# Layer norm written by one tensor_scalar per token tile, in place of a centring and a scaling of both tiles

## The edit

`ln` no longer writes the centred rows. `scale` writes `(X - mean) * rstd` from X by one tensor_scalar per token tile, with mean and rstd as per-partition scalars. `outscale`, the scaling at the end of layer 0, is likewise two tensor_scalar in place of one tensor_tensor. The step orders, PSUM banks and turns of all engines are others too; only the end of the first slot's list is shown here.

```diff
 # outscale
-                    dve.tensor_tensor(X[s][:, :, :], XN[s][:, :, :], RSTD[s][:, 0:2, None].to_broadcast([P, 2, D]), ALU.mult)\
-                       .then_inc(x_ready[s], 1)
+                    for t in range(2):
+                        ins = dve.tensor_scalar(X[s][:, t, :], XN[s][:, t, :], RSTD[s][:, t:t + 1], None, ALU.mult)
+                    ins.then_inc(x_ready[s], 1)
 # ln
                     dve.tensor_scalar(VAR[s][:, part], MV[s][:, part, 1], EPS_OF[4], None, ALU.add).then_inc(moments[s], 1)
-                    centred[s, i] = own_later(dve.tensor_tensor(
-                        XN[s][:, part, :], X[s][:, part, :], MV[s][:, part, 0:1].to_broadcast([P, n, D]), ALU.subtract))
 # scale
                     dve.wait_ge(rstd_ready[s], 2 + LN_NO[blk] + i)
-
-                    dve.wait_ge(dve_done, centred[s, i])
-                    part = slice(i, i + 1) if blk == "3" else slice(0, 2)
-                    n = part.stop - part.start
-                    dve.tensor_tensor(XN[s][:, part, :], XN[s][:, part, :], RSTD[s][:, part, None].to_broadcast([P, n, D]),
-                                      ALU.mult).then_inc(x_ready[s], 1)
+                    for t in (i,) if blk == "3" else (0, 1):
+                        ins = dve.tensor_scalar(XN[s][:, t, :], X[s][:, t, :], MV[s][:, t, 0:1], RSTD[s][:, t:t + 1],
+                                                ALU.subtract, ALU.mult)
+                    ins.then_inc(x_ready[s], 1)
 # ORDER, the end of slot 0's list
-    "N.3.3 T.3.5@5 residual.F.0 T.3.6@2 T.3.7@6 PV3.3.2@3 PV3.3.3@2 OUT3.3.0@6 OUT3.3.1@5 ln.3.0 ln.3.1 "
-    "scale.3.0 scale.3.1 store.3.0 store.3.1 ",
+    "T.3.5@1 N.3.3 T.3.6@7 T.3.7@6 PV3.3.2@4 PV3.3.3@7 OUT3.3.0@4 ln.3.0 OUT3.3.1@0 scale.3.0 ln.3.1 scale.3.1 "
+    "store.3.0 store.3.1 ",
...
```

More of the change, by code:

```diff
@@ L141 @@
     "sp": [
-        0, 3, 3, 3, 2, 2, 1, 3, 1, 1, 1, 1,
+        1, 2, 1, 1, 1, 2, 1, 2, 2, 4, 1, 1, 1, 1,
     ],
     "gp": [
-        1, 1, 1, 1, 3, 2, 3, 1, 1, 3, 3, 1, 3, 3, 1, 1, 1, 1, 2, 1, 1, 1, 1, 2, 1, 1, 1, 1, 2, 1, 1, 1, 1, 4,
-        2, 2,
+        1, 1, 1, 1, 2, 2, 5, 4, 3, 1, 3, 3, 1, 2, 3, 1, 1, 1, 1, 1, 1, 2, 3, 1, 1, 1, 1, 5, 2, 2,
     ],
     "act": [
-        1, 1, 3, 1, 2, 1, 1, 1, 1, 1, 1, 1, 1, 3, 2, 1, 1, 1, 2, 3, 4, 2, 1, 1, 1, 2, 3, 3, 1, 2, 4, 1, 3, 5,
-        1, 1, 5, 2, 4, 1, 1, 3, 5, 1, 2, 1, 1, 1, 2, 1, 2, 1, 5, 1, 2, 1, 2, 2, 2, 3, 1, 1, 1, 17,
+        1, 1, 3, 1, 2, 1, 1, 1, 1, 2, 1, 2, 1, 1, 3, 2, 2, 3, 4, 2, 1, 1, 1, 3, 3, 2, 1, 2, 4, 1, 3, 4, 1, 1,
+        1, 1, 4, 2, 4, 1, 1, 3, 3, 1, 5, 2, 1, 1, 2, 1, 7, 1, 2, 1, 1, 2, 2, 3, 1, 2, 1, 16,
     ],
     "dve": [
-        2, 1, 2, 1, 1, 2, 4, 2, 3, 1, 1, 1, 4, 2, 1, 1, 1, 5, 1, 1, 4, 1, 1, 2, 1, 2, 1, 1, 4, 1, 3, 1, 1, 3,
-        2, 2, 2, 1, 1, 2, 4, 5, 7, 1, 1, 8, 1, 3, 3, 2, 1, 1, 1, 3,
+        3, 1, 2, 3, 4, 2, 2, 1, 1, 1, 6, 3, 1, 5, 1, 1, 4, 1, 1, 2, 1, 2, 1, 1, 4, 1, 3, 1, 1, 3, 2, 2, 2, 1,
+        1, 2, 4, 5, 6, 1, 2, 9, 1, 1, 1, 1, 3, 1, 1, 5,
     ],
     "pe": [
[3 rows of a table removed]
[3 rows of a table added]
     ],
@@ L818, in _ @@
             count = [0]
-            centred, products_done = {}, {}
+            products_done = {}
             def own(ins):
```

## The computation

```python
def rms(x, g, eps): return x * rsqrt(mean(x * x, -1) + eps) * g
def ln(x, eps=1e-5): m = mean(x, -1); return (x - m) * rsqrt(mean((x - m) ** 2, -1) + eps)
# layer 0: softmax attention over ctx, heads of 16
x = rms(x + attn(rms(x) @ Wq, rms(ctx) @ Wk, rms(ctx) @ Wv) @ Wo)
# layer 1: each token sees the context rows within 1 of idx[token]; weights relu(scores)^2 / their sum
x = x + near_attn(rms(x) @ Wq.T, rms(ctx) @ Wk.T, rms(ctx) @ Wv.T, idx) @ Wo.T
# layer 2
x = ln(x + causal_attn(x @ w_qkv.T) @ w_sa_out.T) * g1 + b1      # block "S"
x = ln(x + attn(x @ wq.T, ctx @ wk.T, ctx @ wv.T) @ w_ca_out.T) * g2 + b2   # block "C"
x = ln(x + relu(x @ w_ff1.T + b_ff1) @ w_ff2.T + b_ff2) * g3 + b3     # block "F"
# layer 3: heads of 64
x = ln(x + attn(x @ W_Q, ctx @ W_K, ctx @ W_V) @ W_O)            # block "3"
```

## Baseline

| | |
|---|---|
| time, median of 3 runs | 246.11 us (244.19 to 247.66) |
| the profiled execution | 246.75 us, span of its slowest core 245.0 us |
| spans of the cores | 240.3 to 245.0 us |
| TensorE matmul busy | 215.3 us (88%) |
| VectorE busy | 155.4 us (63%), 291 instructions |
| ScalarE, GpSimd busy | 101.6 us (41%), 75.2 us (31%) |
| chain that ended last, by engine | PE 60%, DVE 17%, DMA 8%, issue 5%, POOL 4%, ACT 3% |

### Its profile

One profiled execution on the slowest core, in us unless ns is written; L12 is line 12 of the kernel. 1 busy time (PEld: TensorE's weight loads), 2 busy tenths in 40 slices (PEclk: granted clock), 3 DMA queues, 4 the chain that ended last, 5 costly groups with the idle time before them and its releaser, 6 DMA issues.

```text
span 245.0 us, 4761 instructions; the slowest of 8 cores (240.3 to 245.0 us)
## 1 busy us (share of the span) xinstructions
PE 215.3 (88%) x1893; PEld 162.6 (66%) x1893; DVE 155.4 (63%) x291; ACT 101.6 (41%) x207; POOL 75.2 (31%) x141
## 2 busy tenths in 40 slices
PE   2799899989989998877977969997999989999992
PEld 0776556876556565655763858875888868788581
DVE  5215664869996996566887890037477880598534
ACT  6743567416420105535436112605247316555700
POOL 5111410544000113436621048001107279036511
PEclk9999999999999999999999997999999999999997
DMA  5999277195154004667404000000000000000002
GB/s 131 279 291 369 102 161 249 50 320 191 44 169 177 0 21 58 98 65 70 162 3 171 4 0 0 3 0 3 0 1 3 0 0 0 3 0 3 0 0 88
DMA packets 26192, 20.13 MB, mean 82 GB/s; under 512 B 20734, under 2 KB 23146, under 8 KB 24890
## 3 DMA queue, kind: packets, MB, share of 16 engines
q1 hardware_dynamic: 25450, 16.67, 25.4%
q0 software_dynamic: 576, 3.15, 4.0%
q10 hardware_dynamic: 144, 0.01, 0.0%
HBM read 16.73 MB, written 3.09 MB: 81 GB/s over the span
## 4 chain that ended last, share of the span: by engine, by line
PE 60%; DVE 17%; DMA 8%; issue 5%; POOL 4%; ACT 3%; SPq 1%; POOLq 0%; DVEq 0%
PE PS L1023 37%; DVE MX L890 6%; PE PS L1218 3%; DMA U<-scratch,ROW 3%; PE PS L1248 3%; DMA scratch<-WIDE 3%; PE PS L1203 3%; PE PS L1079 3%; POOL RSTD L584 2%; PE PS L1262 2%; PE PS L1271 2%; DMA W<-wall 2%; DVE XN L1005 2%; DVE BN L991 2%; PE PS L1197 1%
## 5 line engine op out<-in xcount | busy, mean ns | idle before, releaser
L890 DVE TENSOR_REDUCE MX<-PS 128x8 f32<-128x960 f32 (+2 forms) x32 | 32.1, 1050 | 15.3 <-PE PS L1165 10.5
L1023 PE MATMUL PS<-XT,W 128*128 128x256 f32 x144 | 35.6, 402 | 1.4 <-issue 1.2
L1023 PE MATMUL PS<-W,XT 128*128 128x256 f32 (+1 forms) x128 | 34.9, 413 | 2.1 <-ACT XT L705 0.7
L1023 PEld LDWEIGHTS PS<-XT,W 128*128 128x128 f32 x144 | 28.1, 201 | 6.6 <-issue 2.5
L1023 PEld LDWEIGHTS PS<-W,XT 128*128 128x128 f32 x128 | 23.2, 190 | 9.7 <-issue 4.6
L1023 PE MATMUL PS<-W,WIDE 128*128 128x256 f32 x128 | 28.9, 382 | 0.7 <-ACT WIDE L742 0.7
L1023 PEld LDWEIGHTS PS<-W,WIDE 128*128 128x128 f32 x128 | 23.9, 190 | 4.6 <-ACT WIDE L742 1.2
L584 POOL TENSOR_TENSOR RSTD<-VAR,NHALF 128x2 f32<-128x2 f32 (+1 forms) x10 | 9.2, 920 | 48.8 <-DVE VAR L995 48.8
L626 POOL TENSOR_TENSOR U<-U,REC 128x480 f32<-128x480 f32 x16 | 15.8, 1014 | 24.8 <-DVE REC L942 24.8
L606 POOL CAST MXB<-MX 128x16 bf16<-128x16 f32 x12 | 2.7, 227 | 55.7 <-DVE MX L890 55.7
L1248 PE MATMUL PS<-U 32*120 32x256 f32 (+2 forms) x256 | 16.3, 366 | 2.9 <-DVE MX L890 1.2
(11 more groups left out here) (160 smaller groups left out, 379.0 us busy)
## 6 DMA issues: line engine op xcount, KB each, us to landing
W<-wall SPq DMA_DIRECT2D x9, 1024.0 KB, 8.8
scratch<-WIDE SPq DMA_DIRECT2D x6, 240.0 KB, 4.3
W<-wall SPq DMA_DIRECT2D x4, 256.0 KB, 6.9
ROW<-rows SPq DMA_DIRECT2D x1, 1024.0 KB, 12.6
X<-x SPq DMA_DIRECT2D x2, 256.0 KB, 5.0
scratch<-WIDE SPq DMA_DIRECT2D x2, 256.0 KB, 3.5
VS<-scratch SPq DMA_DIRECT2D x4, 128.0 KB, 3.6
out<-XN SPq DMA_DIRECT2D x4, 128.0 KB, 2.5
```

Source lines behind the costliest of these rows:

```text
L890: dve.tensor_reduce(dst, src, AX.X, ALU.max, negate=True).then_inc(d_empty[s], 1)
L1023: ins = pe.matmul(out, lhs[k], rhs[k], start=(k == 0), stop=(k == len(lhs) - 1))
```

## Timing with the edit

The edit cost 1.6% of the run time.

The changed kernel takes 250.57 us (median of 10 runs, 247.78 to 251.34) against 246.59 us (10 runs, 244.19 to 247.66): ratio 1.0158, 95% interval 1.0113 to 1.0202. It is slower by 1.6%, where 243.6 us was forecast. In the times of the experiments further down, slow runs (one die's cores slowed together, or over 1.5% above the fastest run of the same kernel) are left out.

What follows compares the result with a forecast made beforehand. TensorE, busy 88% of the span, was taken as the bound, with gains only in its idle time. Terms 0.9 + 0.1 + 0.6 + 1.3 = 2.9 us, taken down to 2.5, gave 243.6 us, between 239.5 and 247.5.

Steps and rivals of the forecast that it cites:

- the new orders counted as nothing: Step orders of all engines: set at no gain or loss in the sum, with a wide margin.
- The way in which the time would end on the other side: Before TensorE's transposes: new orders add three waits of 1.6 us, ending at 251 us; slower by over 2%, chance 0.10.
- Delay by other work: Scalings of both tiles: 1.2 us of their time is delay by other work, half expected back, 0.6 us.
- the forecast 9: VectorE in all: loses about 9 us of work.
- the 1.3 us that the sum put on a freer VectorE: Wherever VectorE's reductions hold TensorE: some 15% of the 9 us VectorE loses reaches the end, estimated 1.3 us.
- the 0.9 us: Six scaling pairs and two output scalings: a pair takes 0.59 us, 0.1 us shorter; about 0.9 us less in all.
- The scaling of one tile: The last scaling of one tile: gives 0.13 us, entered as 0.1 us in the sum.
- That the centring cost nothing in the shadow of GpSimd's power: At a layer norm: centring runs beside GpSimd's 1.10 us power, so removing it shortens the chain there by nothing.

## Looking back

### Why the prediction was wrong

It forecast 243.6 us, and the kernel takes 250.6 us against 246.6 before.

**The main cause.** The new orders put GpSimd's residual step of the other batch entry (a multiplication and an addition of 128x512) right behind its power (the variance raised to -0.5) at two norms, so that it runs beside the scaling that TensorE waits for. A pair of scalings that takes 0.73 us alone took 2.69 us there, twice. With those two residual steps made to wait for the scaling, and nothing else changed, the kernel took 245.9 us: 4.7 us less than the changed kernel. The same two waits took the kernel with the new orders and the old arithmetic from 250.8 to 247.3 us.

**The step that failed: the new orders counted as nothing.** They alone, with the old arithmetic, gave 250.8 us. The forecast weighed only the arithmetic, and left the orders to the width of the range. The way in which the time would end on the other side was seen in kind, a longer wait ahead of TensorE's transposes, but put down to steps moved ahead of them and not to what GpSimd does beside the scaling. That three such waits of 1.6 us came to 251 us, near the 250.6 measured, is luck: it was two slow pairs, and what followed the first. The profile before had the sign. There one scaling took 1.47 us, not 0.69, beside GpSimd's normalisation of probabilities (timeline of the kernel before, core 7):

```profile
200.95 2.38 POOL L626 TENSOR_TENSOR U<-U,REC 128x480 f32<-128x480 f32 x2
201.01 1.47 DVE L1005 TENSOR_TENSOR XN<-XN,RSTD 128x512 f32<-128x512 f32 x1 [0.60 <-POOL RSTD L584]
```

**Delay by other work was expected to halve (0.6 us of the sum).** The scalings of both tiles averaged 0.893 us before against 0.685 us undisturbed, and I expected half of that excess back. It grew: the sixteen new instructions took 11.6 us, where sixteen at 0.37 us, half an undisturbed pair, would take 5.9 us. The new form also suffers more from the same neighbour, 1.96 us a pair against 1.06 us for the old scaling. So VectorE lost 2.7 us of busy time and not the forecast 9, and the 1.3 us that the sum put on a freer VectorE had no ground.

**What multiplies it.** At the first of the two norms TensorE waited 3.04 us for the rows, and a stretch at a granted clock of 0.50 followed, that is 1.2 GHz. Sixteen matmuls took 4.72 us there, and 3.72 us in the kernel with the residual held. The stretch around this norm, from the feed-forward sum of entry 0 to the block C sum of entry 1, took 14.18 us against 10.94 us with the residual held. The part of it behind the normalised rows took 8.84 against 7.54 us. So of the 3.2 us lost, 1.96 us are the slow pair and 1.3 us what followed it.

**The size of a pair (most of the 0.9 us).** I took 0.59 us for subtract and multiply over two tiles, 0.1 us less than the old scaling; undisturbed it took 0.73 us, against 0.69 us for the old scaling, so each pair was 0.04 us longer. The output scaling of layer 0, with one scalar and one operation, did take 0.6 us a pair. The scaling of one tile, set 0.13 us shorter, took 0.41 us against 0.42 us.

**That the centring cost nothing in the shadow of GpSimd's power: wrong as well, and in the kernel's favour.** The power took 1.08 us beside the centring and 0.71 us without it, at every norm of both tiles. So the centring had been on the chain to the rows after all, for 0.37 us each time. Not all of that reached the end of a stage: with the new arithmetic in the old orders, the stretch around the first of the two norms became 0.17 us shorter, and the next one, to the feed-forward sum of entry 1, stayed the same.

**What the arithmetic is worth.** In the old orders it gave 246.6 us, a ratio of 1.0001 (0.9853 to 1.0149), with the median core of the profiled run 1.6 us shorter. In the new orders with the residual held it gave 245.9 against 247.3 us, in two sets of runs with overlapping intervals. A gain of the size that I forecast was not shown in the old orders. Why two cores there came over 4 us late was not tried.

### What to carry to other kernels

When two engines may disturb each other, an order of steps that only counts durations is free to put them side by side. Read, for every step on the chain, what the neighbour starts in the same 0.1 us, and hold an operation that nobody needs soon until the one on the chain is done: here two such holds were worth 4.7 us. When a diff comes with new orders, compare where the idle engine's steps moved before pricing the new instructions.

### What the runs showed of the hardware

A VectorE tensor_scalar on SBUF beside a GpSimd tensor_tensor on SBUF looks stopped rather than slowed. In the changed kernel the two scalings of one norm, one for each token tile, took 1.35 and 1.42 us, and 0.41 us each alone; each ended some 0.15 us after one of GpSimd's two residual operations, which kept their 1.26 us. With the new orders and the old arithmetic, the two-input scaling began 0.05 us behind the multiplication and took 1.75 us, and then it was GpSimd's addition that was late, 1.61 us. It works the other way too: the centring stretched the power from 0.71 to 1.08 us. The Trainium skill, "SBUF — State Buffer", section "Who interferes with whom", says of a VectorE instruction in a two-port mode beside one of GpSimd that whoever issues first gets the port pair that they share for the whole instruction and "the other **fully blocks** (not throttle)". The trace agrees, with the 1.35 us of a 0.41 us instruction beside it.

The same section of the Trainium skill lists tensor_scalar among the operations that can enter a two-port mode, and has the two-input form contend only with a GpSimd operation that reads SBUF. Both residual operations read SBUF, and here both forms collide: a pair of tensor_scalar lost 1.96 us and the two-input form 1.06 us. Which mode the scalings ran in, no row shows.

One instruction with two per-partition scalars took 0.41 us for 128x256, and the two-input form 0.42 us, so the new form was no faster at this width. Back to back, a pair with two scalars took 0.73 us, and a pair with one scalar and one operation 0.6 us.

In the kernel with the new orders and the old arithmetic, the same wait of 2.47 us was followed by a granted clock of 0.50 (1.2 GHz) on one core and of 1.00 (2.4 GHz) on another of the same run: 5.20 and 3.69 us for the same sixteen matmuls. The same wait on TensorE therefore had two prices.
